# Expert rows in 32 groups of 256 and 7 of 128 instead of 39 groups of 256

### Which function is being tuned?

```python
router_weights = jax.nn.softmax(xf @ rw + rb, axis=-1)
topw, topi = jax.lax.top_k(router_weights, K)            # K = 2, E = 8
topw = jax.nn.softmax(topw, axis=-1)
combine = jnp.zeros((T, E), xf.dtype).at[jnp.arange(T)[:, None], topi].add(topw)
h = jax.nn.gelu(jnp.einsum('td,edf->etf', xf, w1) + b1[:, None, :], approximate=False)   # D = 256, FF = 1024
eo = jnp.einsum('etf,efd->etd', h, w2) + b2[:, None, :]
out = jnp.einsum('etd,te->td', eo, combine)
```

### What was edited?

The 39 groups become 32 "pairs" of 256 rows and 7 "singles" of 128 rows. A single runs after every fourth pair, except at the end. Each expert's rows are cut into units of 128: as many whole pairs as go, the rest as singles, which the table now has to work out for both kinds. A single does half the transposes, and in the w1 product the same number of matmuls at 128 columns in place of 256; in the w2 product it does half the matmuls. It loads the same 2 MB of weights as a pair. The table's steps go from 14 to 19, and several steps hold two to four instructions; they run on all partitions, and the scratch tile that they use is now reserved in the plan. Six steps that turn row numbers into places of the result table, in stage b, work on 15 bounds in place of 7.

```diff
 GROUP = S
-GROUPS = 2 * B * S // GROUP + E - 1
+HALF = GROUP // 2
+PAIRS = 2 * B * S // GROUP
+SINGLES = E - 1
+GROUPS = PAIRS + SINGLES
+EVERY = PAIRS // (SINGLES + 1)
+SLOTS = [slot for i in range(PAIRS) for slot in [i] + ([PAIRS + i // EVERY] if i % EVERY == EVERY - 1 and i < PAIRS - EVERY else [])]
+ROWS_OF = [GROUP if slot < PAIRS else HALF for slot in SLOTS]
...
-ROWS_SORTED = E * REGION + (E - 1) * GROUP
+SPARE = E * REGION + 4 * GROUP
+ROWS_SORTED = SPARE + (SINGLES + 1) * HALF
...
     if b == B - 1:
-        for i in range(14):
-            plan.step("vector", "table", b, "a", i, us=0.3, after=[("table", b, "a", i - 1)] if i else [("run", b, "a")])
+        for i in range(TABLE_STEPS):
+            plan.step("vector", "table", b, "a", i, us=0.4, after=[("table", b, "a", i - 1)] if i else [("run", b, "a")],
+                      takes=[] if i else ["prob"], gives=["prob"] if i == TABLE_STEPS - 1 else [], prob=("prob", "table"))
...
-    for f in range(FT // 2):
-        bank = ("bank", ("expert", f, g))
-        plan.step("tensor", "expert", g, "b", f, us=1.73,
...
+    for i in range(steps):
+        bank = ("bank", ("expert", i, g))
+        plan.step("tensor", "expert", g, "b", i, us=1.73 if n == GROUP else 1.8,
...
             for kt in range(KT):
-                for q in range(QT):
-                    ins = pe.transpose(bank[:, 0, kt * S + q * P:kt * S + (q + 1) * P], x[:, q, kt * P:(kt + 1) * P], k.identf)
+                for q in range(n // P):
+                    ins = pe.transpose(bank[:, 0, kt * n + q * P:kt * n + (q + 1) * P], x[:, q, kt * P:(kt + 1) * P], k.identf)
...
-            for q in range(QT):
+            for q in range(QT if s.kind == "out" else ROWS_OF[b] // P):
                 for kt in range(kts):
                     ins = pe.matmul(bank[:, 0, q * D:(q + 1) * D], heads[:, kt, q * P:(q + 1) * P], weight[:, kt, :],
...
-            for j in range(2):
-                f = 2 * s.part + j
+            n = S if s.kind == "ff" else ROWS_OF[b]
+            per_bank = 2 * S // n
+            for j in range(per_bank):
+                f = per_bank * s.part + j
                 for kt in range(KT):
-                    ins = pe.matmul(bank[:, 0, j * S:(j + 1) * S], weight[:, kt, f * P:(f + 1) * P], xt[:, kt, :],
+                    ins = pe.matmul(bank[:, 0, j * n:(j + 1) * n], weight[:, kt, f * P:(f + 1) * P], xt[:, kt, 0:n],
                                     start=(kt == 0), stop=(kt == KT - 1))
...
-            for j in range(2):
-                f = 2 * s.part + j
-                ins = act.activation(hidden[:, f, :], bank[:, 0, j * S:(j + 1) * S], ACT.Gelu, bias=b1[:, f:f + 1])
+            n = ROWS_OF[b]
+            per_bank = 2 * S // n
+            for j in range(per_bank):
+                f = per_bank * s.part + j
+                ins = act.activation(hidden[:, f, 0:n], bank[:, 0, j * n:(j + 1) * n], ACT.Gelu, bias=b1[:, f:f + 1])
...
     elif s.part == 1:
-        ins = v.tensor_tensor(t["over"], t["count"].unsqueeze(2).broadcast_to([P, E, S // 16]),
-                              t["steps"].unsqueeze(1).broadcast_to([P, E, S // 16]), ALU.is_gt)
+        v.tensor_tensor(t["over_pairs"], along(t["count"], S // 16), c["pair_steps"], ALU.is_gt)
+        ins = v.tensor_tensor(t["over_units"], along(t["count"], S // 8),
+                              c["unit_steps"].unsqueeze(1).broadcast_to([P, E, S // 8]), ALU.is_gt)
...
-            expert[b] = sp.value_load(k.owner[0:1, b:b + 1], min_val=0, max_val=E - 1)
+            expert[b] = sp.value_load(k.owner[0:1, SLOTS[b]:SLOTS[b] + 1], min_val=0, max_val=E - 1)
...
-            sp.dma_start(tile(s, "x"), rows_of(k.sorted_in, first)).then_inc(k.own(s), 16)
+            sp.dma_start(tile(s, "x")[:, 0:n // P, :], rows_of(k.sorted_in, bass.ds(first, n))).then_inc(k.own(s), 16)
...
-        c.loads["gains"] += [(k.table["steps"], a["steps"].partition_broadcast(P)),
-                            (k.table["upto"].rearrange("p a b -> p (a b)"), a["upto"].partition_broadcast(1)),
-                            (k.table["group_rows"], a["group_rows"].partition_broadcast(1)),
+        c.loads["gains"] += [(flat(k.table["pair_steps"]), a["pair_steps"].partition_broadcast(P)),
+                            (k.table["unit_steps"], a["unit_steps"].partition_broadcast(P)),
+                            (flat(k.table["upto"]), a["upto"].partition_broadcast(P)),
+                            (k.table["slots"], a["slots"].partition_broadcast(P)),
+                            (k.table["single_rows"], a["single_rows"].partition_broadcast(P)),
```

More of the change, by code:

```diff
@@ L508, in first_half @@
     route_steps(plan, b, xt, turned, z)
+TABLE_STEPS = 19
 def route_steps(plan, b, xt, turned, z):
@@ L635, in expert_steps @@
-    for f in range(FT // 2):
-        bank = ("bank", ("expert", f, g))
-        plan.step("tensor", "expert", g, "b", f, us=1.73,
-                  after=[("group_turned", g, "b"), ("w1_load", g, "b")] + ([("expert", g, "b", f - 1)] if f else []),
-                  behind=[("expert_out", g - 1, "b")] if g and f == 1 else [],
-                  takes=["bank"] + (["hidden"] if f == 0 else []), gives=["xt", "w1"] if f == FT // 2 - 1 else [], xt=xt, w1=w1,
+    bank, n, steps = ("bank", ("group_turn", g)), ROWS_OF[g], FT * ROWS_OF[g] // (2 * S)
@@ new lines, in expert_steps @@
+    f = n / GROUP
+    plan.step("tensor", "group_turn", g, "b", us=0.44 * f, after=[("group_load", g, "b")],
+              behind=[("expert", g - 1, "b", 1 if ROWS_OF[g - 1] == GROUP else 0)] if g else [], takes=["bank"], gives=["x"], x=x, bank=bank)
+    plan.step("vector", "group_turned", g, "b", us=0.15 + 0.54 * f, after=[("group_turn", g, "b")], takes=["xt"], gives=["bank"], xt=xt, bank=bank)
+    for i in range(steps):
+        bank = ("bank", ("expert", i, g))
+        plan.step("tensor", "expert", g, "b", i, us=1.73 if n == GROUP else 1.8,
+                  after=[("group_turned", g, "b"), ("w1_load", g, "b")] + ([("expert", g, "b", i - 1)] if i else []),
+                  behind=[("expert_out", g - 1, "b")] if g and i == 1 else [],
+                  takes=["bank"] + (["hidden"] if i == 0 else []), gives=["xt", "w1"] if i == steps - 1 else [], xt=xt, w1=w1,
@@ L641, in expert_steps @@
                   hidden=hidden, bank=bank)
[L642 to L643 removed]
+        plan.step("scalar", "gelu", g, "b", i, us=0.87 if n == GROUP else 1.4, after=[("expert", g, "b", i), ("b1_load", g, "b")],
+                  behind=[("gelu", g, "b", i - 1)] if i else [], gives=["bank"] + (["b1"] if i == steps - 1 else []),
@@ L773, in tensor_program @@
                 weight = tile(s, "w2")
-                until.wait_ge(*done("gelu", b, "b", FT // 2 - 1))
+                until.wait_ge(*done("gelu", b, "b", FT * ROWS_OF[b] // (2 * S) - 1))
                 until.wait_ge(*done("w2_load", b, "b"))
@@ L885, in as_hidden, with rows_of @@
     return qs.rearrange("p h t -> p (h t)").bitcast(F32).rearrange("p (f t) -> p f t", t=S)
-def rows_of(sorted_rows, first):
-    return sorted_rows[bass.ds(first, GROUP), :].rearrange("(q p) d -> p q d", p=P)
+def rows_of(sorted_rows, rows):
+    return sorted_rows[rows, :].rearrange("(q p) d -> p q d", p=P)
 def scalar_program(act, k, phase):
@@ L984, in scalar_program @@
         elif s.kind == "group_store":
+            n, slot = ROWS_OF[b], SLOTS[b]
+            first = slot * GROUP if slot < PAIRS else PAIRS * GROUP + (slot - PAIRS) * HALF
             until.wait_ge(*done("group_sum", b, "b"))
-            act.dma_start(k.sorted_out[b], tile(s, "y")).then_inc(k.own(s), 16)
+            act.dma_start(rows_of(k.sorted_flat, slice(first, first + n)), tile(s, "y")[:, 0:n // P, :]).then_inc(k.own(s), 16)
         else:
@@ L1020, in vector_program @@
             rows = k.rows.rearrange("p b t k -> p (b t k)")
-            n = rows.shape[1]
-            per_row = lambda x: x.unsqueeze(1).broadcast_to([P, n, E - 1])
+            n, parts = rows.shape[1], 2 * E - 1
+            start, shift = [x.rearrange("p e k -> p (e k)") for x in (k.part_start, k.part_shift)]
+            per_row = lambda x: x.unsqueeze(1).broadcast_to([P, n, parts])
             if s.part == 0:
+                v.tensor_tensor(k.step, shift[:, 1:2 * E], shift[:, 0:parts], ALU.subtract)
                 ins = v.tensor_copy(k.row_f, rows)
             elif s.part == 1:
-                ins = v.tensor_tensor(k.past, k.row_f.unsqueeze(2).broadcast_to([P, n, E - 1]), per_row(k.run[:, 0, 1:E]), ALU.is_ge)
+                ins = v.tensor_tensor(k.past, k.row_f.unsqueeze(2).broadcast_to([P, n, parts]), per_row(start[:, 1:2 * E]), ALU.is_ge)
             elif s.part == 2:
-                ins = v.tensor_tensor(k.past, k.past, per_row(k.gap[:, 0:E - 1]), ALU.mult)
+                ins = v.tensor_tensor(k.past, k.past, per_row(k.step), ALU.mult)
             elif s.part == 3:
@@ L1127, in vector_program @@
             until.wait_ge(*freed(s, "xt"))
```

(97 more changed lines are left out.)

16 lines of the change are left out of this document (7 added, 9 removed).

### What did one profiled run look like?

The page is one execution under the profiler, slowest core; times in us unless marked ns, Lnnn a source line. Parts: engine busy times, 40 slices in busy tenths (PEclk is TensorE's granted clock), DMA queues, the critical chain, the costliest instruction groups (busy, mean ns, idle before and its releaser), DMA issues. The chain is left out here.

```text
span 3229.7 us, 61791 instructions
## 1 busy us (share of the span) xinstructions
PE 3020.0 (94%) x23913; PEld 2459.4 (76%) x24016; DVE 1570.3 (49%) x4057; ACT 1544.5 (48%) x3403; POOL 872.7 (27%) x991
## 2 busy tenths in 40 slices
PE   7899999999999999876999999889999999999996
PEld 5788877788888777764888888656777777777774
DVE  4644454775556655452101011266566666666542
ACT  4555455565555566342222222145556555655552
POOL 2221213333223324222000000242234434433231
PEclk8999999999999999986999999899999999999997
DMA  9743536555645663724676665474435554656241
GB/s 165 110 64 45 62 50 84 96 79 76 79 63 76 81 84 67 193 44 159 209 230 210 199 205 192 98 111 65 51 60 73 77 77 63 82 75 79 40 56 25
DMA packets 394607, 319.34 MB, mean 99 GB/s; under 512 B 151711, under 2 KB 378271, under 8 KB 394303
## 3 DMA queue, kind: packets, MB, share of 16 engines
q1 hardware_dynamic: 371062, 276.77, 48.0%
q0 software_dynamic: 8272, 23.73, 3.0%
q10 hardware_dynamic: 14981, 14.89, 1.6%
HBM read 134.33 MB, written 37.22 MB: 53 GB/s over the span
## 5 line engine op out<-in xcount | busy, mean ns | idle before, releaser
L938 ACT ACTIVATE a_prob<-a_bank 128x512 f32<-128x512 f32 (+1 forms) x640 | 339.0, 599 | 108.7 <-PE a_bank L728 105.2
L1087 DVE TENSOR_REDUCE a_maxima<-a_bank 128x2 f32<-128x512 f32 (+3 forms) x576 | 338.2, 645 | 102.9 <-PE a_bank L708 102.6
L974 ACT ACTIVATE b_group_hidden<-b_bank,b_b 128x256 f32<-128x256 f32 x312 | 131.0, 471 | 421.6 <-PE b_bank L796 421.6
L938 ACT ACTIVATE c_prob<-c_bank 128x512 f32<-128x512 f32 (+1 forms) x512 | 263.2, 599 | 142.2 <-PE c_bank L728 140.4
L1087 DVE TENSOR_REDUCE c_maxima<-c_bank 128x2 f32<-128x512 f32 (+2 forms) x448 | 266.5, 638 | 95.2 <-PE c_bank L708 93.8
L796 PE MATMUL b_bank<-b_group_xt,b_w 128*128 128x256 f32 x1248 | 284.3, 381 | 0.8 <-DVE b_group_xt L1128 0.8
L780 PE MATMUL b_bank<-b_w,b_group_hidden 128*128 128x256 f32 x1248 | 275.8, 379 | 0.9 <-ACT b_group_hidden L974 0.9
L841 PE MATMUL a_bank<-a_causal_b,keep_identb 128*128 128x256 bf16 (+1 forms) x768 | 244.3, 318 | 34.2 <-DMA a_qs<-a_shift 25.0
L780 PEld LDWEIGHTS b_bank<-b_w,b_group_hidden 128*128 128x128 f32 x1248 | 237.0, 190 | 33.5 <-ACT b_group_hidden L974 1.3
L796 PEld LDWEIGHTS b_bank<-b_group_xt,b_w 128*128 128x128 f32 x1248 | 235.6, 191 | 32.0 <-DVE b_group_xt L1128 1.2
L1133 DVE TENSOR_TENSOR b_group_y<-b_bank,b_b 128x512 f32<-128x512 f32 x39 | 27.0, 692 | 364.8 <-PE b_bank L780 364.8
(11 more groups left out here) (239 smaller groups left out, 6475.9 us busy)
## 6 DMA issues: line engine op xcount, KB each, us to landing
b_w<-in_L_xattn_e_w SPq DMA_DIRECT2D x78, 1024.0 KB, 7.2
a_qs<-a_parts_q SPq DMA_DIRECT2D x384, 128.0 KB, 4.5
c_qs<-c_parts_q SPq DMA_DIRECT2D x288, 128.0 KB, 4.4
a_ks<-a_parts_k SPq DMA_DIRECT2D x192, 128.0 KB, 5.5
c_ks<-c_parts_k SPq DMA_DIRECT2D x96, 128.0 KB, 6.0
b_group_x<-sorted_in SPq DMA_DIRECT2D x39, 256.0 KB, 6.7
sorted_out<-b_group_y ACTq DMA_DIRECT2D x39, 256.0 KB, 5.1
sorted_in<-a_zeros SPq DMA_DIRECT2D x8, 1024.0 KB, 8.7
```

The lines of the kernel that those rows point to most:

```text
L938: act.activation(prob[0:rows, first:first + cols], bank[0:rows, 0, 0:cols], ACT.Exp, scale=SCALE).then_inc(k.own(s), 1)
L974: ins = act.activation(hidden[:, f, :], bank[:, 0, j * S:(j + 1) * S], ACT.Gelu, bias=b1[:, f:f + 1])
L1087: v.tensor_reduce(maxima[:, q:q + qn, h:h + n].rearrange("p q h -> p h q"), bank[:, 0, 0:cols].rearrange("p (j q n) -> p j q n", j=n, q=qn ...
```

### How fast was the old version?

| what | value |
|---|---|
| time, median of 3 runs | 3234.26 us (3228.45 to 3242.9) |
| profiled execution: span of the trace (its own time apart from that is not recorded) | 3229.7 us |
| PE busy in the span | 3020.0 us (94%) |
| DVE, ACT, POOL busy | 1570.3, 1544.5, 872.7 us |
| stage a, to the last product before the routing of the last sequence | 0 to 1476 us |
| from there to the first group's rows on PE | 1476 to 1505 us |
| stage b | 1505 to 2074 us |
| stage c | 2074 to 3230 us |

### What did the forecast say?

The prediction took TensorE to bound stage b, where the change acts. From 3234 us it took 50 for seven singles, added 4 for the table and 1 for waits: 3189 us, range 3175 to 3206.

### Faster or slower?

Run time went down by 0.77%.

| | kernel before | changed kernel |
|---|---|---|
| median time, first set of runs | 3232.86 us (4 runs) | 3207.86 us (3204.25 to 3213.62, 4 runs) |
| ratio, 95% interval | 1 | 0.9923 [0.99, 0.9946] |
| span of the profiled run | 3229.7 us | 3205.3 us |
| last sequence routed, its rows cast | 1487.68 us | 1499.61 us |
| first group's rows on PE (end of stage a) | 1505.22 us | 1517.33 us |

What follows compares the result with a forecast made beforehand.

Steps and rivals of the forecast that it cites:

- 50 less 1 for waits: Stage b: seven singles save 7 x 7.1 = 50 us on the path, with waits of no more than 1 us in all.
- TensorE sets stage b: Stage b: TensorE bounds it, busy 559.63 of 569 us; DMA share rises from 0.62 to about 0.68.
- a small group costs about half: Stage b: a single of 128 rows costs 7.1 us, a whole group 14.25 us.
- the way in which the time was to end on the other side: Stage b w1 records stay at 0.216 us, leaving 25 us, which stage a loses: 3238 us; chance of slower 0.02.
- the cost of a small group as it stands in the order: Stage b: a single costs 0.22 + 3.46 + 3.46 = 7.1 us.
- the table as 4 us on the path: Between stages a and b: table takes 9 us instead of 4.5, ends at 1497, so the stage starts 4 us later.
- stage a moves by some microseconds either way, by its order: Stage a: two added constant loads may reorder it by some microseconds either way; no term in the sum.

### Why was the prediction right in its sign and too large?

**Main cause.** The kernel became 25 us faster (3232.86 to 3207.86 us) because seven groups of 256 rows became groups of 128. Stage b, from the first group's rows on TensorE to the first matmul of the last stage, shrank from 572.1 to 530.3 us. It would have been some 37 to 39 us faster overall, but the larger row bounds, which the change puts in front of nearly all tiles of the on-chip memory, moved them by 96 bytes per partition, and the transfers of the first stage became slower. With the 96 bytes alone in the kernel before it took 3244.71 in place of 3230.9 us; with the tiles of the changed kernel moved back to the old remainder by 256 it took 3194.21 us.

The forecast, 3189 us, was 18.9 us too fast. By the profiles, stage b gave 41.8 us where 50 less 1 for waits were forecast (7.2 us short), stage a with the turn to stage b took 12.1 us more where 4 were forecast (8.1 over), and stage c took 5.3 us more where nothing was forecast; the rest is the difference between medians and profiles.

**Right: TensorE sets stage b, and a small group costs about half.** A matmul record at 128 columns was taken at 0.108 us, from transposes of the same shape, and measured 0.111; the way in which the time was to end on the other side, weight loads that hold such records at 0.216 us, did not come about. Half the rows take about half the time although every weight is still loaded, and the same 2 MB per group from memory came in time: at a DMA share of 0.65 the only gaps of TensorE between the groups were those for VectorE's copy, 0.78 us behind each small group.

**Wrong: the cost of a small group as it stands in the order.** It was summed from its matmuls, 7.1 us, with 1 us of waits in all. It cost 8.29. The sum did not ask what runs beside VectorE's copy of the transposed rows. A large group has four w1 steps, and the transposes for the next group stand behind the second; a small one has two, so they stood behind its last, and about 0.95 us from the last transpose to the next product lay bare, seven times. With the transposes one step earlier a small group cost 7.25 us, stage b took 522.98 in place of 530.32 us, and the kernel 3199.83 us, 8 us less. The gain of stage b, forecast as 50, was 41.8 us.

**Wrong: the table as 4 us on the path.** The table of groups was forecast to take 9 us and to delay the next stage by 4, the time by which it would end behind the last scatter's instruction. It took 7.15 us in place of 4.54, and the time from the routing of the last sequence to the first group's rows on TensorE grew by 0.2 us. The step that failed is the reading that the table is the last to end: the first weight load came 6.51 us after the last scatter's instruction in all nine profiles, with the table's end 0.5 us ahead of that instruction's end in the kernel before and 1.6 us behind it in the changed one. That the turn of the stages waits for the scatter was read from these traces and not tried.

**Wrong: stage a moves by some microseconds either way, by its order.** The prediction gave the two added loads of constants some microseconds either way, by the order that they bring, and nothing in its sum. The step that failed is the one that looked for side effects only in the order of the instructions. Stage a ended 12.1 us later, and the cause is the address of the tiles. With the old order put back the changed kernel took 3208.84 us; the kernel before with the five loads of constants and the new order took 3229.84 us beside 3234.91; with the larger clear of the row table alone it took 3233.62. None of the three is the cause. The kernels with the tiles 224 bytes past a multiple of 256 had the first group's rows on TensorE at 1511.9 to 1523.5 us (four profiles), those at 128 bytes at 1503.7 to 1508.0 (four), and the changed kernel with tiles at a multiple of 256 at 1492.3, whichever kernel it was and whichever order stage a had.

**How the address acts.** The main queue moved the same 276.25 MB in 1625 us of each engine at 224 bytes past a multiple of 256 (50.7% of 3205.3 us), 1555 at 128 (48.7% of 3192.9) and 1439 at 0 (45.3% of 3177.0). Its 206,848 packets of 1,024 bytes alone took 96.0, 91.9 and 84.9 ns in the mean, and 69, 65 and 55 ns in the median. In attention, q is split into three bfloat16 parts, and transfers copy them in pieces of 1,024 bytes from one tile of the on-chip memory into another, where they are stacked. These copies landed after 4.7, 4.5 and 4.3 us in the median, and TensorE's wait in stage a for the last part of that stack fell from 31.6 to 25.1 and 22.0 us. That is 6.5 of the 11.4 us by which stage a became shorter from 224 to 128, and 3.1 of the 13.7 from 128 to 0. The rest was not traced to single waits. TensorE's idle time in stage a fell by 10.7 and then by 7.0 us in all; at the second step it was also busy for 6.7 us less with the same instructions, and the time up to the routing of the first sequence in which it was granted the lower of its clock levels (1.2 GHz) fell from 34.1 to 23.9 us. Most of the gain lies ahead of the routing of the first sequence, which came at 545.59, 537.46 and 527.19 us; that little else is ready at the start would fit with this, but was not tried. (That moment scatters: four profiles at 224 have it at 539.55 to 551.16 us, four at 128 at 535.41 to 537.46.) Stage c makes such copies too, and was only 1.2 us shorter at 128 and 3.1 at 0 than at 224.

Two other readings of the offset do not fit. That the engines read and write such tiles more slowly: in stage a VectorE was busy for 833.2, 832.4 and 831.6 us, ScalarE for 798.9, 798.3 and 798.8. That every transfer suffers: in the midst of stage b, where the tiles of weights and rows have the same three remainders and the transfers run from and to device memory, the packets of 1,024 bytes of the main queue took 53.7, 55.0 and 54.0 ns in the mean, those of the stored results 49.4, 48.4 and 47.2, and the stage took 530.3, 530.4 and 530.2 us. What is left are the transfers of stage a, above all the copies within the on-chip memory; the packets were not told apart by transfer, and whether the reading or the writing side is the slow one was not tried.

**What stays open.** By the profiles, 41.8 us from stage b less 12.1 for stage a and 5.3 for stage c give 24.4 us, where the medians give 25.0. The 5.3 us of stage c are not explained by the change. Over the nine profiles that stage took 1151.9 to 1161.2 us, and it goes with the time in which TensorE was granted the lower clock level in it: 70.3 us in the kernel before and 82.5 in the changed one, 70.3 to 73.3 in the three shortest profiles, 88.6 and 92.8 in the two longest. Why the clock is granted otherwise for the same instructions, no run here shows.

### What carries over to other kernels?

A constant that grows in front of a kernel's tiles changes the address of every tile behind it: where a kernel copies much within the on-chip memory, compare the remainders by 256 before and after a change, and the transfer queue's share of time at equal bytes, before looking for a cause in the order. When a piece of work is halved, ask which waits of the neighbours its second half used to cover. A step between two stages costs nothing while another path there, here (as the traces read) the last scatter, ends later.

### What did the runs show of the hardware that was not expected?

- Tiles at a multiple of 256 bytes per partition in place of 224 past one made the same instructions 1.0% faster, 3207.86 to 3176.71 us, and at 128 past one 0.4%; in the profiles, 25.0 of 28.3 and 11.4 of 12.4 us of that came in stage a, and stage b stayed at 530.2 to 530.4 us.
- A float32 matmul record with 128x128 weights and 128 columns started every 0.111 us, half of the 0.216 at 256 columns: the weight load did not hold it up.
